# Second buffers for distances, bias parts and value rows, a sixth head in the ring, and two operations of TensorE at other slots

## What was changed

dq_s, ajp and TOE get a second buffer, used in turn (dq_s and ajp by the head's number, TOE by the pair of heads), and the ring of Qs, Ks and tab holds six heads instead of five. The waits for reuse name an older head accordingly. The expert stage takes the second TOE buffer and the first of dq_s, and TOE is no longer loaded again for head 29. On the SyncE queue the loads of queries and keys come first in an iteration, the TOE load comes after the WT loads, and the dq_s load comes right behind its store. The distance product moves from slot 11 to slot 8 and the transposes of the output from slot 9 to slot 10, where TensorE has one more wait. The diff, cut to its core:

```diff
-RING = 5
+RING = 6
-        dq_s = sb("dq_s", [P, N])
-        ajp = sb("ajp", [P, 3, NJ, P], BF16)
+        dq_s = sb("dq_s", [P, 2, N])
+        ajp = sb("ajp", [P, 2, 3, NJ, P], BF16)
-        TOE = sb("TOE", [P, SPAN, HD])
+        TOE = sb("TOE", [P, 2, SPAN, HD])
...
-            return h % 2 == 0 or h == hm - 1
+            return h % 2 == 0
...
 # SyncE, iteration h
-                if on(-1) and fresh(h - 1):
-                    wait(sp, y_psum, h - 1)
-                    own = toe_d[bass.ds(place(h - 1)[1], 1), 0:SPAN, :].rearrange("a v d -> a (v d)")
-                    sp.dma_start(TOE[:, :, :].rearrange("p a b -> p (a b)"),
-                                 rows(own, own.offset, [[HD, P], [1, SPAN * HD]])).then_inc(toe_in, 16)
-                if on(3):
-                    sp.wait_ge(dq_out, 16 * (h + 4))
-                    wait(sp, aj_parts, h + 3)
-                    sp.dma_start(dq_s[:, :], rows(dq_d, 1, [[DROW + 1, P], [1, N]])).then_inc(dq_in, 16)
+                if on(4):
+                    wait(sp, s2_ready, SLOTS * (h - 1))
+                    load_queries(h + 4)
+                    load_keys(h + 4)
                 if on(0):
                     sp.wait_ge(mparts_ready, h + 1)
...
-                if on(4):
-                    wait(sp, s2_ready, SLOTS * h)
-                    load_queries(h + 4)
                 if on(2):
...
-                if on(4):
-                    load_keys(h + 4)
+                if on(0) and fresh(h):
+                    wait(sp, y_psum, h - 2)
+                    own = toe_d[bass.ds(place(h)[1], 1), 0:SPAN, :].rearrange("a v d -> a (v d)")
+                    sp.dma_start(TOE[:, h // 2 % 2, :, :].rearrange("p a b -> p (a b)"),
+                                 rows(own, own.offset, [[HD, P], [1, SPAN * HD]])).then_inc(toe_in, 16)
...
                     sp.dma_start(dq_d[:, 64:64 + N], dq_e[:, :]).then_inc(dq_out, 16)
+                    sp.wait_ge(dq_out, 16 * (h + 5))
+                    wait(sp, aj_parts, h + 3)
+                    sp.dma_start(dq_s[:, h % 2, :], rows(dq_d, 1, [[DROW + 1, P], [1, N]])).then_inc(dq_in, 16)
...
 # GpSimd
-                    wait(pool, aj_out, 16 * (h + 3))
+                    wait(pool, aj_out, 16 * (h + 2))
...
 # TensorE
-                    if s == 11 and on(4):
+                    if s == 8 and on(4):
-                        misc_free(h, (top_read, h + 1), (on_ready, h - 1), (aj_copied, h + 4, 2))
+                        misc_free(h, (top_read, h + 1), (on_ready, h - 2), (aj_copied, h + 4, 2))
...
-                    if s == 9 and on(-2):
-                        misc_free(h, (aj_copied, h + 4, 2), (top_read, h + 1))
+                    if s == 10 and on(-2):
+                        misc_free(h, (aj_copied, h + 4, 2), (top_read, h + 1), (dq_copied, h + 5))
...
 # ScalarE: dq_e copy
-                    if s == 11 and on(4):
+                    if s == 8 and on(4):
...
 # VectorE: output scaling
-                    if s == 9 and on(-2):
+                    if s == 10 and on(-2):
```

More of the change, by code:

```diff
@@ L193, in program @@
         WPf = WP[:, :, :].rearrange("p a b -> p (a b)")
-        TOEf = TOE[:, :, :].rearrange("p a b -> p (a b)")
+        TOEf = TOE[:, :, :, :].rearrange("p k a b -> p (k a b)")
         CF, fz = cut(PT, 0, [P, 512])
@@ L260, in program @@
         assert 8 * I == 704
-        XBT = [TOEf[:, 256 * p:256 * p + 256] for p in range(2)]
-        EH = [TOEf[0:I, 512 + 256 * p:768 + 256 * p] for p in range(2)]
+        TOE1 = TOE[:, 1, :, :].rearrange("p a b -> p (a b)")
+        XBT = [TOE1[:, 256 * p:256 * p + 256] for p in range(2)]
+        EH = [TOE1[0:I, 512 + 256 * p:768 + 256 * p] for p in range(2)]
         EG = [dq_e[0:I, 256 * p:256 * p + 256] for p in range(2)]
-        EY = [dq_s[:, 512 * p:512 * p + 256].rearrange("p (a n) -> p a n", n=P) for p in range(2)]
+        EY = [dq_s[:, 0, 512 * p:512 * p + 256].rearrange("p (a n) -> p a n", n=P) for p in range(2)]
         Y = XNA
@@ L529, in iteration @@
                         sp.wait_ge(wt_in[(t - 2) % 3], 48 * ((t - 2) // 3 + 1))
-                    sp.dma_start(aj_d[t % 2].rearrange("n p x -> p n x"), ajp[:, :, :, :].rearrange("p n j d -> p n (j d)")).then_inc(aj_out, 16)
+                    sp.dma_start(aj_d[t % 2].rearrange("n p x -> p n x"), ajp[:, t % 2, :, :, :].rearrange("p n j d -> p n (j d)")).then_inc(aj_out, 16)
                 if h in (13, 16):
@@ L663, in iteration @@
                 if 0 <= h + 3 < HEADS:
-                    wait(pool, aj_out, 16 * (h + 3))
-                    high, mid, low = (ajp[:, n, :, 0:DIST] for n in range(3))
-                    rest = dq_s[:, :].rearrange("p (a n) -> p a n", n=P)[:, :, 0:DIST]
+                    wait(pool, aj_out, 16 * (h + 2))
+                    high, mid, low = (ajp[:, (h + 3) % 2, n, :, 0:DIST] for n in range(3))
+                    rest = dq_s[:, (h + 3) % 2, :].rearrange("p (a n) -> p a n", n=P)[:, :, 0:DIST]
                     for part in range(2):
@@ L887, in near @@
                     ins = mm(PS[TILE * q:TILE * q + TILE, 6, 32 * a + 4 * (J0 + k):32 * a + 4 * (J1 + k)],
-                             TOE[:, SPAN - 4 * b - 4:SPAN - 4 * b, :].rearrange("p a b -> p (a b)"), WP[:, J0:J1, 4 * b:4 * b + 4],
+                             TOE[:, h // 2 % 2, SPAN - 4 * b - 4:SPAN - 4 * b, :].rearrange("p a b -> p (a b)"), WP[:, J0:J1, 4 * b:4 * b + 4],
                              start=k == 0 and a == 0)
@@ L967, in iteration @@
                                 J = 4 * part + a
-                                pe.matmul(PS[:, bank, a * P:a * P + DIST], dq_s[0:DIST, J * P:(J + 1) * P],
+                                pe.matmul(PS[:, bank, a * P:a * P + DIST], dq_s[0:DIST, (h + 3) % 2, J * P:(J + 1) * P],
                                           ident[0:DIST, 0:DIST], start=a == 0, stop=False, is_transpose=True,
@@ L1142, in iteration @@
                         act.wait_ge(aj_psum, 2 * h + 7 + part)
-                        act.activation(dq_s[:, 512 * part:512 * part + 512].rearrange("p (a n) -> p a n", n=P)[:, :, 0:DIST],
+                        act.activation(dq_s[:, (h + 3) % 2, 512 * part:512 * part + 512].rearrange("p (a n) -> p a n", n=P)[:, :, 0:DIST],
                                        PS[:, 6 + part, :].rearrange("p (a n) -> p a n", n=P)[:, :, 0:DIST],
@@ L1404, in _ @@
             step(dve.memset(PS[:, 5, 0:256], 0.0))
-            dve.memset(ajp[:, :, :, DIST:P], 0.0).then_inc(psum_zeroed, 1)
+            dve.memset(ajp[:, :, :, :, DIST:P], 0.0).then_inc(psum_zeroed, 1)
             def project(groups):
```

## The computation

```python
q, k, v = (qkv[0] * scale, qkv[1], qkv[2])
attn = jnp.einsum('bhid,bhjd->bhij', q, k)
rp = _rp_bucket(N)                       # clip(j - i, -31, 31) + 31
qL = jnp.einsum('bhid,hdm->bhim', q, rpe_k_table)
attn = attn + jnp.take_along_axis(qL, rp[None, None], axis=-1)
kL = jnp.einsum('bhjd,hdm->bhjm', k * scale, rpe_q_table)
attn = attn + jnp.swapaxes(jnp.take_along_axis(kL, rp[None, None], axis=-1), 2, 3)
attn = jax.nn.softmax(attn, axis=-1)
out = jnp.einsum('bhij,bhjd->bhid', attn, v)
S = jax.vmap(lambda a, seg: jax.ops.segment_sum(a, seg, num_segments=NUM_BUCKETS))(a_t, rp)
out = out + jnp.einsum('inbh,hnd->bhid', S, rpe_v_table)
```

## Where the time went without the edit

| | before |
|---|---|
| median of 3 runs | 1496.84 us |
| the profiled execution's own time | 1502.38 us |
| its span | 1500.6 us |
| TensorE busy | 1317.9 us (88%) |
| VectorE busy | 992.7 us (66%) |
| GpSimd busy | 799.4 us (53%) |
| ScalarE busy | 792.3 us (53%) |
| mean granted TensorE clock | 0.928 |
| data moved by DMA | 260.10 MB, 173 GB/s |

### One profiled run, no edit

One profiled execution on the slowest core, in us unless ns is written; L12 is line 12 of the kernel. 1 busy time (PEld: TensorE's weight loads), 2 busy tenths in 40 slices (PEclk: granted clock), 3 DMA queues, 4 the chain that ended last, 5 costly groups with the idle time before them and its releaser, 6 DMA issues. The chain is left out here.

```text
span 1500.6 us, 75221 instructions
## 1 busy us (share of the span) xinstructions
PE 1317.9 (88%) x32698; PEld 919.7 (61%) x32698; DVE 992.7 (66%) x2077; ACT 792.3 (53%) x1408; POOL 799.4 (53%) x1000
## 2 busy tenths in 40 slices
PE   2785489989999898998989899999999999999987
PEld 1352246666666666666668666666666666666655
DVE  7684277777777777777644466666666666666752
ACT  1342236656666565565642265666656666566644
POOL 3453444544454454445545356766666666666633
PEclk9898579999999999999985599999999999999989
DMA  4544565666666656655556367667667666666542
GB/s 98 140 143 141 161 189 183 208 197 196 193 186 192 193 178 182 179 179 171 155 177 171 98 185 199 194 195 199 196 177 202 195 197 196 179 196 198 152 106 58
DMA packets 167209, 260.10 MB, mean 173 GB/s; under 512 B 33980, under 2 KB 89397, under 8 KB 166886
## 3 DMA queue, kind: packets, MB, share of 16 engines
q1 hardware_dynamic: 155414, 248.46, 54.3%
q0 software_dynamic: 11472, 6.83, 3.5%
HBM read 145.14 MB, written 112.37 MB: 172 GB/s over the span
## 5 line engine op out<-in xcount | busy, mean ns | idle before, releaser
L1430 DVE TRANSPOSE_TENSOR_REDUCE tops<-PS 128x16 f32<-128x512 f32 x1024 | 692.6, 703 | 286.1 <-PE PS L721 274.3
L1120 ACT ACTIVATE PT<-PS 128x512 f32<-128x512 f32 x1024 | 584.5, 596 | 410.8 <-PE PS L721 403.4
L721 PE MATMUL PS<-Qs,Ks 73*32 73x512 bf16 (+28 forms) x11904 | 665.1, 322 | 29.9 <-issue 11.2
L721 PEld LDWEIGHTS PS<-Qs,Ks 73*32 73x32 bf16 (+1 forms) x11904 | 330.1, 98 | 196.7 <-issue 39.1
L721 PE MATMUL PS<-PT,Vst 128*9 128x256 f32 (+7 forms) x7552 | 352.3, 287 | 28.6 <-issue 27.7
L721 PE MATMUL PS<-WT,eye 96*32 96x96 bf16 (+2 forms) x4352 | 307.3, 207 | 0.5 <-issue 0.5
L721 PEld LDWEIGHTS PS<-PT,Vst 128*9 128x9 f32 x7552 | 192.2, 91 | 100.6 <-issue 40.2
L640 POOL COPY WP<-PT 128x768 f32<-128x768 f32 x128 | 118.4, 925 | 228.3 <-ACT PT L1120 163.4
L721 PEld LDWEIGHTS PS<-WT,eye 96*32 96x32 bf16 x4352 | 197.0, 99 | 21.5 <-issue 1.7
L675 POOL TENSOR_TENSOR dq_s<-dq_s,ajp 128x508 f32<-128x508 f32 x128 | 145.1, 1156 | 0.0
L628 POOL DMA_INDIRECT acc_d<-XNA,tok_i x64 | 100.9, 1576 | 75.8 <-DMA acc_d<-XNA,tok_i 62.1
(11 more groups left out here) (200 smaller groups left out, 1134.8 us busy)
## 6 DMA issues: line engine op xcount, KB each, us to landing
aj_d<-ajp SPq DMA_DIRECT2D x64, 768.0 KB
WT<-aj_d SPq DMA_DIRECT2D x192, 256.0 KB, 4.2
dq_d<-dq_e SPq DMA_DIRECT2D x64, 512.0 KB, 3.0
dq_s<-dq_d SPq DMA_DIRECT2D x64, 512.0 KB, 5.6
TOE<-toe_d SPq DMA_DIRECT2D x33, 768.0 KB, 6.4
q_stack<-PT SPq DMA_DIRECT2D x24, 256.0 KB, 2.5
Qs<-q_stack SPq DMA_DIRECT2D x64, 96.0 KB
Ks<-k_stack SPq DMA_DIRECT2D x64, 96.0 KB
```

Of the source, the lines that this page charges most:

```text
L721: return pe.matmul(o, l, r, start=start, stop=stop, skip_group_check=True)
L1120: act.activation(PT[:, TILE + N * J + 512 * half:TILE + N * J + 512 * half + 512], PS[:, 2 + u % 2, :], ACT.Exp).then_inc(s2_read, 1)
L1430: dve.tensor_reduce(tops[:, (h + 1) % 2, 16 * (s % 2):16 * (s % 2) + 16, s // 2], PS[:, s % 2, :].rearrange("p (c i) -> p c i", i=TILE), A ...
```

## Forecast, written ahead of the run

Attention stages were taken as TensorE-bound. Most of 31 us (0.54 us a head, 57 heads) and 11 us of long waits, a little from transposes, less 5 to 8 us, gave net about 37 us: 1460 us, between 1436 and 1489.

## Measured

The kernel now needs 8.6% more time.

| | before | after |
|---|---|---|
| median of four runs | 1501.07 us (1495.9 to 1506.3) | 1631.13 us (1614.7 to 1642.4) |
| ratio, 95% interval | | 1.086 (1.080 to 1.093), slower |
| the profiled execution's own time | 1502.38 us | 1626.65 us |
| its span | 1500.6 us | 1623.9 us |
| TensorE busy | 1317.9 us | 1353.6 us |

The account below looks back on a forecast made before the run.

Parts of the forecast that it names:

- The load comes off the path: Attention heads: earlier product, load right behind its store and separate TOE buffer remove TensorE's wait for distances, 42.2 us in 21 waits.
- I count most of both: TensorE's waits for distances: 0.54 us a head times 57 heads, 31 us, plus 11 us of few long waits, mostly won.
- the gain of 37 us: Whole kernel: net saving from the removed distance waits, after 5 to 8 us of idle time reappearing as other waits.
- The slower transposes: Transposes following a wait for distances: 1.03 and 0.85 us against 0.59 and 0.44, counted as a little more gain.
- 5 to 8 us against the gain: Attention heads: the dq_e copy of about 1 us still holds up the exponentials; part of the idle time reappears as waits.
- Moved to slot 8, some 3.4 us earlier: Distance product in each head: moved from slot 11 to 8 at 1.14 us a slot, helping take the load off the path.
- The way to the other side: Each head: TensorE's extra wait shifts its padded stream and slot 8 delays exponentials; 1520 us; slower by over 1%: 0.06.
- The other half: Each head: product at slot 8 with the copy behind it holds exponentials at a worse place; part of the 1520 us case.

## Looking back

### Why the prediction was wrong

**The measured cause.** The kernel went from 1501 to 1631 us because TensorE waits for its own instructions. Its stream comes in blocks of 256 over the same DMA engines as the data, four blocks a head. The distance product moved from slot 11 to 8, so the load of distances, which waits for it, and behind it in the new queue order the store of bias parts and the loads of queries and keys now start just before TensorE enters one of these blocks. The load of the next block then starts 4.0 us after that entry instead of 2.2 (medians of 27 heads; 4.8 us with one padding instruction less a head: the extra wait of the change makes a head 1025 instructions, and the edges slide through it unless that is padded away). Stalls at block edges, idle time where a new block begins, went from 67 to 158 us. The runs that show it: with the two slots put back and everything else of the change kept, the kernel took 1504.6 us, with 48 us of such stalls; with the slots as changed, the slide padded away and the store of bias parts cut from 128 to 16 partitions, 1505.3 us; with all bytes sent and these transfers held back by some 2.4 us, the stalls at the end of that block went from 99.2 to 0.5 us. That last kernel still took 1592.9 us, 1.053 of the kernel before, as the waits for the rows of maxima (the small load Qs<-mparts of every head) grew from 3.7 to 44.8 us: the timing of the transfers is shown to make the load late, and it is not the whole of the loss.

**"The load comes off the path" held.** The forecast was that an earlier product, an earlier load and the second buffers take the wait for the distances away. It was 42.2 us and is 15.8 in every run with second buffers, within 1 us. The first maximum comes 5.2 us earlier, and the stretch across the expert stage is 5.9 us shorter.

**"I count most of both" failed: the gain of 37 us.** The sum was too high to begin with. It spread the 14.8 us of waits between 900 and 1400 us over all heads, which gave 31 us, and added 11 us of long waits, so that it counted the whole 42.2. The waits of the kernel before don't lie like that (total us, times, longest; first from 0 to 220 us, then from 300 to 900):

```profile
PE PS L968 <- DMA dq_s<-dq_d: 19.3, 2, 10.9
...
PE PS L968 <- DMA dq_s<-dq_d: 4.8, 5, 1.5
```

The first two waits are those of the start, and 15.8 us of them stay after the change, so some 26 us were there to be won. The slower transposes that the forecast put down to the wait stood in a stretch of low granted clock, 0.51 from 1094.9 to 1098.3 us. And even where no loss came from the slots, with only buffers, ring and queue order changed, the kernel took 1504.6 us against 1494.1. In the trace of that kernel the 27 us won at the distances were given back at the next short transfer, the rows of maxima (4.1 to 34.0 us, 33 waits), and at the clock; that execution took 1523.1 us, so the share of the clock in the median is smaller. I had set 5 to 8 us against the gain, for waits behind ScalarE; the wait that came was for a DMA. In the new queue order the rows are issued behind the load of distances, the store of bias parts and over 200 KB of queries and keys. The trace bears this out: in the 30 heads in which TensorE waited for the rows, they were issued 0.7 us after they were ready (median) and landed 6.4 us after the transpose that they come from; in the other heads it was 0.03 and 5.5 us, and in the kernel before 0.03 and 5.8.

**"Moved to slot 8, some 3.4 us earlier" was taken as free.** This is the step that failed most: the forecast had the earlier product only as a gain. With the transposes of the output moved from slot 9 to 10, it cost about 105 us (1610.0 with both at the places of the change and the slide padded away, 1504.6 with both at the old ones); the two were not moved apart. I looked at who waits for the product and at the engines, and did not ask what else is in flight when the transfers behind it start. The trace before had it: 54.7 us of waits for "issue", which I took as fixed, and a queue of kind "instruction".

**The way to the other side named the stream padded to 1024 and put it at 1520 us.** The forecast named, as the way to a slower kernel, TensorE's extra wait in each head and the copy of the product at a worse place. An extra instruction a head is indeed expensive, 48 us when it is put into the kernel before (1542.2 against 1494.1). In the changed kernel it counted for some 20 us of the 130 (1631.1 to 1610.0). I had priced both together at 1 us a head and given a slower kernel a chance of 0.06. The other half, that the copy at slot 8 holds up the exponentials, was not seen as a large term: with the copy at slot 8 and one store cut, the kernel took 1505.3 us. What goes with the slots in every run is TensorE's wait for the maxima of VectorE, 8 to 9 us with the old slots and 18 to 26 with the new.

**The clock adds to it.** In the heads, outside start and expert stage, the granted clock was at its lower level for 42 us before and 132 us after; 25 of the 26 such stretches after begin within 5 us of the end of a gap of over 1 us between matmuls. One stall of the kernel after lasts from 1102.75 to 1104.84 us. This is the stretch around it and the one behind it, and then the latter in the kernel before (length, busy us and instructions of TensorE's matmuls, its weight loads, VectorE, ScalarE and GpSimd, then granted clock, DMA share and GB/s):

```profile
1100.00:1104.00 4.00, 2.75 (x72) 1.59 (x64) 2.54 (x5) 1.79 (x3) 0.48 (x1) 1.00 0.82 265
1104.00:1112.00 8.00, 7.16 (x120) 5.24 (x120) 3.89 (x7) 2.66 (x5) 2.45 (x5) 0.64 0.15 16
...
1104.00:1112.00 8.00, 7.57 (x259) 5.16 (x255) 5.04 (x10) 4.18 (x8) 3.87 (x6) 1.00 0.79 240
```

That is 120 matmuls in 8 us at a clock of 0.64, where the kernel before does 259 at 1.00, though not of the same mix. The Trainium skill, "TensorE: Matmul & The Clock Gate", section Part 1: The HAM clock gate, says that the gate follows how busy TensorE has been; the trace agrees. TensorE's busy time rose by 36 us with the same work; half of the added time at the low clock, over the whole span, is 34 us.

**What stays open.** What part of the first heads' loss comes from the queue order and what from the slots was not separated (the first 29 heads take 557 us before, 577 with the slots back, 599 with the slots of the change and the slide padded away, 612 with the transfers held). Nor was the order of the queue undone alone, or the product's slot moved without that of the transposes. The second late edge, one block before the worst, has 52 us of stalls with the slots of the change, 23 us before and 32 with the slots back; neither the smaller store (64) nor the held transfers (52) helped it. Moving the edges by 64 or 128 instructions brought it to about 20; why it is late was not tested.

### What to carry to other kernels

An engine whose instructions stream in while it works has one more input, and its loads share the DMA engines with the data. Before moving a large transfer earlier, look at which short transfers (instructions, small rows that everyone waits for) are asked for at that moment, and ask of "issue" waits of a busy engine whether they are waits for such a load. Bunching transfers that used to be spread over a head can cost more than the wait it removes, and here one instruction a head that does nothing cost 3% in an unrolled loop whose length was a multiple of the block.

### What the runs showed of the hardware

- TensorE's instructions came in packets of 16.4 KB, about 256 instructions; two such loads never started less than 3.2 us apart, and a block was hardly ever entered less than 1.2 us after its packet ended (0.8 us at the least). Among the loads that started within 1.5 us of the entry into the block before, 59% of 396 were still late where that block, without its stall, ran in less than 4 us, and 2% of 943 where it took longer: a dense block stalls even when its successor is asked for in time.
- The delay of such a load follows the data in flight. Counted from the entry into the block before, or from 2.3 us after the start of the load before if that is later, it was in the kernel before 0.5 us in the median with fewer than 8 DMA engines busy (mean of the next 2 us), and 2.3 us with 14 or more; in the kernel after, 1.1 and 2.2 us. The packet itself took about 1 us in each. The Trainium skill, "DMA: Bandwidth & Descriptors", section Queues, rings and completion order, says that a DMA engine takes turns between its queues, a whole packet of several descriptors at a time; that such a load waits longer when the data queue is full agrees. Whether this rule alone makes the 4.8 us of the worst edge, no run here shows.
- The program with the slide padded away took 1607.0 to 1617.6 us; with 64 more idle instructions ahead of its first work it took 1556.4 to 1604.1, and with 128 of them 1602.4 to 1626.4.
